# Decoder layer on one core: the order of self-attention's work on TensorE within a batch

**Trace summary.** The page is one execution under the profiler, slowest core; times in us unless marked ns, Lnnn a source line. Parts: engine busy times, 40 slices in busy tenths (PEclk is TensorE's granted clock), DMA queues, the critical chain, the costliest instruction groups (busy, mean ns, idle before and its releaser), DMA issues.

```text
span 1204.5 us, 25109 instructions
## 1 busy us (share of the span) xinstructions
PE 1158.1 (96%) x9483; PEld 893.8 (74%) x9483; DVE 811.9 (67%) x1498; ACT 584.2 (49%) x962; POOL 547.8 (45%) x444
## 2 busy tenths in 40 slices
PE   6999999999899999999999999999999988999997
PEld 5788888887778888878878878778788766444443
DVE  8677666667566566565665666666665588787885
ACT  4223222326255445444454444454444567588784
POOL 5021121015355665675665675775665331333330
PEclk9999999999999999999999999999999999999999
DMA  6222323425633344344343353352442686122111
GB/s 197 84 85 89 118 76 106 149 83 172 163 105 81 84 124 109 78 131 104 80 134 93 79 139 81 86 154 60 102 134 49 178 231 192 62 67 70 61 70 44
DMA packets 75252, 129.46 MB, mean 107 GB/s; under 512 B 18352, under 2 KB 34868, under 8 KB 75139
## 3 DMA queue, kind: packets, MB, share of 16 engines
q1 hardware_dynamic: 62739, 104.28, 31.0%
q0 software_dynamic: 12416, 23.96, 6.1%
q10 hardware_dynamic: 8, 0.00, 0.0%
HBM read 68.96 MB, written 11.22 MB: 67 GB/s over the span
## 4 chain that ended last, share of the span: by engine, by line
PE 85%; DVE 8%; ACT 2%; issue 1%; SPq 1%; DMA 1%; ACTq 0%; DVEq 0%; POOL 0%
PE xa_psR L2086 28%; PE sa_psR L61 16%; PE xa_psO L2143 8%; PE xa_psM L2119 7%; PE xa_psS L2100 6%; PE sa_psE L759 4%; PE xa_psM L1251 4%; PE xa_psO L1269 3%; DVE xa_m_part L1906 3%; PE xa_psS L1251 2%; DVE sa_et L511 1%; PE sa_psO L776 1%; PE xa_psR L2029 1%; PE xa_psO L2153 1%; DVE xa_k_space L1137 1%
## 5 line engine op out<-in xcount | busy, mean ns | idle before, releaser
L1906 DVE TENSOR_REDUCE xa_m_part<-xa_psM 112x1 f32<-112x376 f32 x512 | 266.2, 544 | 217.2 <-PE xa_psM L2119 214.5
L1809 ACT ACTIVATE space<-xa_psS 125x448 f32<-125x448 f32 x384 | 208.4, 544 | 171.6 <-PE xa_psS L2100 169.5
L1663 POOL TENSOR_TENSOR xa_sum_space<-xa_sum_space,space 125x896 f32<-125x896 f32 x112 | 238.5, 2130 | 97.0 <-ACT space L1809 92.6
L2119 PE MATMUL xa_psM<-xa_k,xa_q 104*112 104x376 f32 x512 | 159.9, 351 | 4.8 <-DVE xa_m_part L1906 2.5
L2100 PE MATMUL xa_psS<-xa_q,xa_k 104*125 104x224 f32 x768 | 145.7, 271 | 2.1 <-ACT space L1809 2.0
L2100 PEld LDWEIGHTS xa_psS<-xa_q,xa_k 104*125 104x125 f32 x768 | 137.4, 187 | 5.2 <-ACT space L1809 3.2
L2119 PEld LDWEIGHTS xa_psM<-xa_k,xa_q 104*112 104x112 f32 x512 | 87.1, 175 | 24.9 <-DVE xa_m_part L1906 8.6
L2143 PE MATMUL xa_psO<-space,cv 125*32 125x224 f32 x1536 | 94.8, 359 | 0.9 <-ACT space L1809 0.9
L1646 POOL TENSOR_SCALAR xa_oT_hi<-xa_o_f 128x224 fp32r<-128x224 f32 x32 | 25.3, 791 | 153.9 <-DVE xa_o_f L1922 153.9
L2086 PE MATMUL xa_psR<-xa_cT_hi,w_lo 128*128 128x376 f32 x256 | 90.9, 355 | 0.0
L2086 PE MATMUL xa_psR<-xa_cT_lo,w_hi 128*128 128x376 f32 x256 | 86.3, 337 | 0.0
(11 more groups left out here) (223 smaller groups left out, 2655.2 us busy)
## 6 DMA issues: line engine op xcount, KB each, us to landing
xa_k<-xa_k_st SPq DMA_DIRECT2D x378, 94.0 KB, 2.2
xa_q<-xa_q_st SPq DMA_DIRECT2D x192, 56.0 KB, 2.0
cv<-in_L_ffn_w_gate_dram SPq DMA_DIRECT2D x14, 512.0 KB, 4.9
cv<-in_ctx_dram POOLq DMA_DIRECT2D x7, 1000.0 KB, 12.6
cv<-in_L_ffn_w_down_dram SPq DMA_DIRECT2D x10, 512.0 KB, 7.1
cv<-in_L_ffn_w_up_dram SPq DMA_DIRECT2D x9, 512.0 KB, 6.1
sa_x_raw<-in_x_dram SPq DMA_DIRECT2D x8, 448.0 KB, 7.4
sa_rows<-in_x_dram SPq DMA_DIRECT2D x8, 448.0 KB, 4.0
```

The lines of the kernel that those rows point to most:

```text
L1663: nc.gpsimd.tensor_tensor(p_sum[:], before, tile, ALU.add).then_inc(p_summed, 1)
L1809: nc.scalar.activation(pT[:, (s + i) % 2, j], psS[0:KB, (HG * i + j) % EXP_BANKS, 0:2 * N], ACT.Exp).then_inc(exp_done, 1)
L1906: V.tensor_reduce(m_part[:, t, jj, seg:seg + 1], psM[0:T, seg, 0:SEG], AX.X, ALU.max).then_inc(mx_read, 1)
L2119: M.matmul(psM[0:T, seg, 0:SEG], q4[0:ROWS, g, jj, t * T:(t + 1) * T], k4[0:ROWS, g % 2, jj, seg * SEG:(seg + 1) * SEG], start=True, stop= ...
```

**Old kernel.**

| what | us |
|---|---|
| time, median of 3 runs | 1206.69 (1205.47 to 1211.38) |
| the profiled execution's span | 1204.5 |
| TensorE busy | 1158.1 (96%) |
| VectorE busy | 811.9 (67%) |
| ScalarE busy | 584.2 (49%) |
| GpSimd busy | 547.8 (45%) |

**Reference program.**

```python
def attn(x, Wq, Wk, Wv, Wo, G1, G2, gamma, beta, theta):   # x: layernorm of the input
    q, k, v = silu(x @ Wq), silu(x @ Wk), x @ Wv            # 16 heads of 32
    q, k = lrpe(split(q), theta), lrpe(split(k), theta)     # [t*cos(ang), t*sin(ang)]
    energy = einsum('bhnd,bhmd->bhnm', q, k) * tril         # no softmax
    out = einsum('bhnm,bhmd->bhnd', energy, v) -> (b, n, 512)
    out = (out @ Wo) * sigmoid(x @ G1 @ G2)
    return layernorm(out) * gamma + beta
```

**Modification.** On TensorE the last values of a batch are computed at the start of the next iteration, just ahead of its first energies; T is projected behind those energies and not at the end of the iteration; the gates come behind the second output and not behind the last energies. So the gates' place in the banks changes with that of the transposed x, and ScalarE and VectorE take their work in the matching order.

```diff
--- before.py
+++ after.py
@@ -185,11 +185,11 @@
         full = {r: sem("full_" + r) for r in "ABC"}
         read = {r: sem("read_" + r) for r in "ABC"}
 
-        place = {"Y0": "A", "Y1": "B", "X0": "C", "X1": "A", "G0": "B", "G1": "C",
+        place = {"Y0": "A", "Y1": "B", "G0": "C", "G1": "A", "X0": "B", "X1": "C",
                  "QK0": "A", "QK1": "B", "QK2": "C", "V0": "A", "QK3": "B", "V1": "C", "T": "A"}
         phases = (["X0", "X1", "QK0", "QK1", "QK2", "V0", "QK3", "V1", "T"],
-                  ["X0", "X1", "G0", "G1", "QK0", "QK1", "QK2", "V0", "QK3", "V1", "T"],
-                  ["Y0", "Y1", "X0", "X1", "G0", "G1", "QK0", "QK1", "QK2", "V0", "QK3", "V1", "T"],
+                  ["G0", "G1", "X0", "X1", "QK0", "QK1", "QK2", "V0", "QK3", "V1", "T"],
+                  ["Y0", "Y1", "G0", "G1", "X0", "X1", "QK0", "QK1", "QK2", "V0", "QK3", "V1", "T"],
                   ["Y0", "Y1", "G0", "G1"],
                   ["Y0", "Y1"])
         order = {r: [[n for n in names if place[n] == r] for names in phases] for r in "ABC"}
@@ -375,8 +375,8 @@
             def turn_x(half, b, u):
                 filled(act, f"X{half}", u)
                 if not (isinstance(b, int) and b == 0):
-                    act.wait_ge(full["A"], u["A"].after("X1") - 1)
-                    act.wait_ge(full["C"], u["C"].after("X0") - 1)
+                    act.wait_ge(full["A"], u["A"].start)
+                    act.wait_ge(full["C"], u["C"].start)
                 ks = slice(2 * half, 2 * half + 2)
                 nc.scalar.activation(xT_hi[:, ks], bank[place[f"X{half}"]][:, 0:2 * N].rearrange("p (k n) -> p k n", k=2),
                                      ACT.Copy).then_inc(xT_hi_ready, 1)
@@ -422,23 +422,20 @@
                 for n in range(3):
                     nc.scalar.activation(fw[:, n], fw[:, n], ACT.Abs, accum_out=fw_sum[:, n:n + 1]).then_inc(fw_summed, 1)
 
-            def project_next(b, u):
-                for g in range(3):
-                    silu(g, b + 1, u)
-                copy_v(0, b + 1, u)
-                silu(3, b + 1, u)
-                copy_v(1, b + 1, u)
-                copy_t(b + 1, u)
-
             def iteration(b, u, last=False):
+                gate(b, u)
                 split_o(0, b)
                 if not last:
                     turn_x(0, b + 1, u)
                     turn_x(1, b + 1, u)
-                gate(b, u)
+                    for g in range(3):
+                        silu(g, b + 1, u)
+                    silu(3, b + 1, u)
                 split_o(1, b)
                 if not last:
-                    project_next(b, u)
+                    copy_v(0, b + 1, u)
+                    copy_v(1, b + 1, u)
+                    copy_t(b + 1, u)
                     sum_ffn_parts(b)
 
             u = uses(0)
@@ -613,6 +610,7 @@
             def iteration(b, u, gated=None, last=False, between={}):
 
                 mask_energies(0, b)
+                split_t(b)
                 if not last:
                     statistics(b + 1)
                     mean_and_variance(b + 1)
@@ -634,17 +632,13 @@
                 if gated is not None:
                     output_statistics(b - 1, u)
                     centre_output(b - 1)
-                if not last:
-                    rotate(0, b + 1, u)
+                for g in range(NG):
+                    rotate(g, b + 1, u)
+                    if g in between:
+                        between[g]()
+                    if g == 1 and gated is not None:
+                        finish_output(b - 1)
                 split_o(1, b)
-                if gated is not None:
-                    finish_output(b - 1)
-                if not last:
-                    for g in range(1, NG):
-                        rotate(g, b + 1, u)
-                        if g in between:
-                            between[g]()
-                    split_t(b + 1)
 
             def make_rows():
                 dve.wait_ge(rows_made, 2)
@@ -689,7 +683,6 @@
             rotate(2, 0, u)
             split_weight(3)
             rotate(3, 0, u)
-            split_t(0)
             iteration(0, uses(1))
             iteration(1, uses(2, 1), uses(1), between={1: make_rows, 2: make_bias})
             with dve.Fori(2, B - 1) as b:
@@ -791,31 +784,34 @@
 
             def iteration(b, u, earlier, first=False, last=False):
 
+                if not first:
+                    attend(3, b - 1, earlier)
                 energies(0, b)
+                if first:
+                    pe.wait_ge(g_split, 3)
+                project_t(b, earlier)
                 if not first:
                     project_o(0, b - 1, u)
                 energies(1, b)
                 attend(0, b, earlier)
                 if not first:
                     project_o(1, b - 1, u)
+                gates(b, u, earlier)
                 energies(2, b)
                 attend(1, b, earlier)
                 if not last:
                     transpose_x(0, b + 1, u)
                     transpose_x(1, b + 1, u)
                 energies(3, b)
-                gates(b, u, earlier)
                 attend(2, b, earlier)
-                if not last:
-                    project_qk(0, b + 1, u)
-                attend(3, b, earlier)
-                if not last:
-                    project_qk(1, b + 1, u)
-                    project_qk(2, b + 1, u)
-                    project_v(0, b + 1, u)
-                    project_qk(3, b + 1, u)
-                    project_v(1, b + 1, u)
-                    project_t(b + 1, u)
+                if last:
+                    attend(3, b, earlier)
+                    return
+                for g in range(3):
+                    project_qk(g, b + 1, u)
+                project_v(0, b + 1, u)
+                project_qk(3, b + 1, u)
+                project_v(1, b + 1, u)
 
             pe.wait_ge(const_made, CONSTS)
             u = uses(0)
@@ -829,8 +825,6 @@
             project_v(0, 0, u)
             project_qk(3, 0, u)
             project_v(1, 0, u)
-            pe.wait_ge(g_split, 3)
-            project_t(0, u)
             iteration(0, uses(1), uses(0), first=True)
             pe.wait_ge(w_split_lo, 4)
             iteration(1, uses(2, 1), uses(1))
```

**Predicted.** TensorE, busy 96% of the span, was taken to bound the self-attention. Wait +10.4, visits -2.8 and first batch -2 gave about +5.5 us on 1206.7: 1212 us, range 1205 to 1217.

**Outcome.** Run time went up by 0.84%.

The changed kernel took 1219.48 us (median of 6, 1216.25 to 1220.46) against 1208.85 us of the kernel before (median of 6, 1205.47 to 1211.38): ratio 1.0084, 95% interval 1.0066 to 1.0103. It is slower, by 10.6 us; forecast were about 5.5. The spans of the profiled executions differ by more, 1218.8 against 1204.5 us, with a mean granted clock of 0.992 against 0.998; so what follows counts within the self-attention, batch by batch.

What follows compares the result with a forecast made beforehand.

Steps and rivals of the forecast that it cites:

- a wait on one bank: Between T and the first output, both in bank A: TensorE stands still about 1.5 us a batch, 10.4 us in 7.
- the mask and the copies of the values stay hidden: Group 0's mask adds little to the wait; the value copies, 0.44 + 0.60 us on ScalarE, hide behind the new energies.
- The visits to the small tiles: TensorE's switches between 32-row and full-array work: two visits fewer a batch at 0.2 us, about 2.8 us saved in 7.
- 2 us back in the first batch: While the first batch's energies are masked, TensorE idles; the moved products and gates fill some 2 us of that once.
- the base: Time of the kernel before, to which the forecast added its sum of changes: 1206.7 us.

Runs made afterwards that it cites:

- second set: The changed kernel, unchanged, measured again beside the kernel before: 1217.27 us (5 runs) against 1209.22 (8 runs), ratio 1.0067.

**Why the prediction was right about the wait and wrong about the size.**

The prediction said 1212 us, about 5.5 us slower, between 1205 and 1217 us; measured were 1219.5 us, 10.6 over the kernel before, and 1217.3 in a second set, 8.1 over it.

**The main cause: a wait on one bank, as foreseen.** T and the first output use the same PSUM bank. With the order changed, TensorE finishes T, waits for ScalarE's copy and VectorE's split of it, and only then may write the output: seven waits, 9.3 us in all. Moving T alone, in the otherwise untouched kernel, cost 1.55 us a batch and 11.4 us in all (1219.4 us); laying T in another bank, in the otherwise whole change, took the wait away and the time to 1207.0 us, 0.9994 of the kernel before. The prediction said 1.5 us a batch; the last product of T and the first of the output now start 1.63 us apart where 0.11 would do, 1.52 us. This term was right, and so was that the mask and the copies of the values stay hidden. The Trainium skill, page "Perfetto Trace Analysis", section "Optimizing Tensor Performance", asks that independent groups of matmuls rotate through different banks, so that the copying out of one overlaps the next. The two traces agree, with 1.35 us of idle time in a shared bank and none in separate ones.

**The visits to the small tiles: right in kind, a little too large.** The prediction took 0.2 us for each visit of TensorE to work on 32 rows or 32 columns, and two visits less a batch, 0.4 us. With the gates alone moved a batch took 33.80 us and not 33.96, so 0.16; gates and last values together, without the wait, gave 0.33 (33.96 to 33.63). The last values were not moved alone; their 0.17 is the difference. So a batch of the changed kernel costs +1.2 us and not +1.1, over seven batches 8.4 us and not 7.6. The Trainium skill, page "TensorEngine Tiling (Array Packing)", section "Key Properties", says that a change of tiling mode drains TensorE. The traces agree, with 0.09 us more between two starts at the entry (0.20 against 0.11) and as much at the exit (0.32 against 0.23).

**The step that failed: 2 us back in the first batch.** The prediction let T and the gates fill idle time of TensorE there once, for 2 us. The runs gave 0.55 us. TensorE's starts in the first batch of the kernel before (first value product, energies of groups 0, 1 and 2, and the first projection of the next batch; lines between them left out):

```profile
25.56 0.39 PE L61 MATMUL sa_psR<-w_hi,sa_xT_hi 128*112 128x512 f32 x1
35.24 1.42 PE L759 MATMUL sa_psE<-sa_q_rot,sa_k_rot 32*112 32x224 f32 x32
38.43 1.42 PE L759 MATMUL sa_psE<-sa_q_rot,sa_k_rot 32*112 32x224 f32 x32 [1.77 <-DVE sa_et L511]
41.61 1.42 PE L759 MATMUL sa_psE<-sa_q_rot,sa_k_rot 32*112 32x224 f32 x32 [1.05 <-DVE sa_et L511]
47.48 0.37 PE L61 MATMUL sa_psR<-sa_xT_hi,w_hi 128*128 128x224 f32 x1
```

The same of the changed kernel, in an execution without a fall of the clock there:

```profile
26.19 0.39 PE L61 MATMUL sa_psR<-w_hi,sa_xT_hi 128*112 128x512 f32 x1
34.72 1.42 PE L752 MATMUL sa_psE<-sa_q_rot,sa_k_rot 32*112 32x224 f32 x32
38.12 1.42 PE L752 MATMUL sa_psE<-sa_q_rot,sa_k_rot 32*112 32x224 f32 x32 [0.45 <-DVE sa_et L508]
42.33 1.42 PE L752 MATMUL sa_psE<-sa_q_rot,sa_k_rot 32*112 32x224 f32 x32 [1.44 <-DVE sa_et L508]
47.56 0.37 PE L61 MATMUL sa_psR<-sa_xT_hi,w_hi 128*128 128x224 f32 x1
```

The stretch took 21.92 us before and 21.37 now. T fills the wait behind the first mask, but its split then stands on VectorE between the first and the second mask, together with the row statistics: the two masks start 4.20 us apart and not 3.18, and TensorE waits longer for the second one. With T alone moved this is plainest: the first wait fell from 1.77 to 0.24 us, and the second grew from 1.05 to 2.29, so that 1.24 of the 1.53 us came back. The gates do fill: with them alone moved the first wait stayed 1.77, the second fell from 1.05 to 0.41, and the stretch took 21.28 us (27.73 to 49.01). I had counted TensorE's idle time as free without asking which engine made it; VectorE was the limit there, and T put more on it ahead of the mask that TensorE needed. With that term the sum is 7 x 1.2 - 0.55, 7.9 us, against 8.1 measured in the second set.

**The remaining 2.8 us of the first set go with a lower clock; why it was lower is open.** The mean granted clock of an execution lay between 0.992 and 0.998 for the kernel before alone. A fit over 39 executions of the two kernels gives 0.9 us for each 0.001 less, and 8.1 us between the kernels at the same clock (an estimate). Of the changed kernel's first six executions four had 0.992; in the second set the medians of both kernels were 0.995, and the ratio 1.0067. At 0.995 the changed kernel took 1216.3 and 1217.3 us, the kernel before 1207.9 to 1209.5, which is 7 to 9 us. The two profiled executions of the changed kernel, one and the same program, differ by 4.6 us: 1.2 in the stretch above (22.54 us against 21.37), where the clock fell to half (0.50) for about 3 us in one and not in the other, and 3.4 behind the self-attention, where it was 0.66 against 1.00 over 1020 to 1030 us. Ahead of the fall in the first batch TensorE had stood still for 1.65 us; 1.44 us in the other execution, and 1.77 us in the kernel before, were followed by no fall. Putting T of the first batch back ahead of the energies neither removed the fall in the first batch nor made the kernel measurably faster (ratio 1.0073, interval 1.0048 to 1.0098). That the order has no part in it is not shown: of all executions on record, 7 of 20 with the wait in their program had 0.992, and 2 of 48 without it. What makes the clock fall in one execution and not in another is open.

So 1212 missed 1219.5 by four things: the base, 1206.7 from three executions where six gave 1208.9 (2.2 us), the visits (0.8), the first batch (1.5) and what goes with the clock (2.8). The first batch is the largest term of the sum that was mis-sized. The range had no term for the base or the clock, and its upper end, 1217, rested on a sum with a gain that was not worked out on the engine that limited it.

**What to carry to other kernels.**

When work is moved next to a neighbour, look up what buffer the two share, and what copy had been hiding between them: here one letter in the table of banks was worth 10 to 12 us (1217.3 and 1219.5 in two sets against 1207.0; 1.54 us a batch in seven batches), and a saved visit to the small tiles, at 0.16 us a batch, about 1.1 us in seven. Before counting idle time of the busiest engine as room to be filled, ask which engine makes it, and whether the moved work puts something on that engine too.

**What was not expected of the hardware.**

The mean granted clock of single executions of one program varied by half a per cent. It fell for about 3 us to half, the 1.2 GHz level: in the first batch, and between 1000 and 1030 us (mean 0.83 over 1000 to 1010 and 0.66 over 1020 to 1030 us in the changed kernel, 0.83 over 1010 to 1020 alone in the kernel before). The start varied too: TensorE's products of 224 columns started 0.21 us apart up to 20.8 us in the profiled execution of the kernel before and up to 22.3 us in that of the changed kernel, and 0.11 apart after that, with the same order of products until then and a granted clock of 1.00 in both. With the gates alone moved it was up to 24.2 us. In the first two the first value product came at 25.56 and 26.23 us, 0.7 us apart, ahead of any work whose order on TensorE was changed. What sets the moment is open.
